# The gate's work one chunk in front, a three-piece end and a one-row load in an adaptive-norm FFN kernel

## The edit

In the up stage the gate's quantization, sigmoid and product of chunk n+1 are issued ahead of the eviction and the maxima of chunk n; the product of chunk 0 stands before the loop. The last chunk is evicted, measured and stored in three pieces (1024, 512 and 512 columns) in place of two halves. The row is found as well as the chunk: a maximum per partition over all chunks is transposed by TensorE into one PSUM row, and VectorE takes its largest entry and its place. SyncE then loads that row of both tensors, laid out as 16 partitions by 128, in place of the chunk in two halves. The flag takes the second largest row into account too. The first down chunk is prepared in four quarters, its products are ordered by quarter, and the filler is 13 matmuls, the transpose and 40 matmuls in place of 96 in a loop.

```diff
...
         prod = m_slot(4, CH, F32)
+        p_row, g_row, u_row, prod_row = [v[0:16, 0:CH // 16] for v in (p_top, g_top, u_top, prod)]
         uq.append(carve(wgf, 20480, CH, I16))
...
         halves = [slice(q * CH // 2, (q + 1) * CH // 2) for q in range(2)]
+        quarters = [slice(q * CH // 4, (q + 1) * CH // 4) for q in range(4)]
+        pieces = [halves[0], quarters[2], quarters[3]]
         pz, py, ptr = 0, [1, 2, 3], 4
         part_ps = psum[:, ptr:ptr + 4, :].rearrange("p (q a) n -> p q a n", q=2)
         part_ps = [part_ps[:, :, 0, :], part_ps[:, :, 1, 0:3 * P]]
+        row_ps = psum[0:1, 1, 0:P]
         z_bank, w_bank, x_bank, y_bank = [psum[:, 2 * n:2 * n + 2, :] for n in range(4)]
...
-            def up_chunk(n, m, uses, last):
-                store_raw(n, m, u_evac, up_scr, u_stored, uses)
+            def pass_gate(n):
                 sp.wait_ge(gg_ok, n + 1)
-                if not last:
-                    load_gate(n + 2, m % 2, gin_in)
-                sp.dma_start(g_scr[bass.ds(n, 1)].rearrange("a p n -> p (a n)"), gg[m % 2]).then_inc(gg_stored[m % 2], 16)
+                if n + 2 < NCH:
+                    load_gate(n + 2, n % 2, gin_in)
+                sp.dma_start(g_scr[n], gg[n % 2]).then_inc(gg_stored[n % 2], 16)
+            pass_gate(0)
             sp.wait_ge(wdn_out, 16 * NUH)
             for n in range(NCH - 1):
-                up_chunk(n, n % 2, n // 2, n == NCH - 2)
+                store_raw(n, n, u_evac, up_scr, u_stored, n // 2)
+                pass_gate(n + 1)
                 if n % 3 == 0 and n // 3 < NU:
...
             load_up(0)
-            sp.wait_ge(gg_ok, NCH)
-            sp.dma_start(g_scr[NCH - 1], gg[1]).then_inc(gg_stored[1], 16)
-            for q in range(2):
+            for q, v in enumerate(pieces):
                 sp.wait_ge(u_evac[1], NCH // 2 + q)
-                sp.dma_start(up_scr[NCH - 1][:, halves[q]], raw[1][:, halves[q]]).then_inc(u_stored[1], 16)
+                sp.dma_start(up_scr[NCH - 1][:, v], raw[1][:, v]).then_inc(u_stored[1], 16)
             for p in range(2):
-                sp.wait_ge(u_stored[p], 16 * (NCH // 2 + p))
+                sp.wait_ge(u_stored[p], 16 * (NCH // 2 + 2 * p))
                 sp.wait_ge(gg_stored[p], 16 * NCH // 2)
...
             sp.wait_ge(top_ok, 1)
-            at = sp.value_load(top_at[0:1, 0:1], min_val=0, max_val=NCH - 1)
-            for q in range(2):
-                for dst, scr in ((p_top, up_scr), (g_top, g_scr)):
-                    sp.dma_start(dst[:, halves[q]], scr[bass.ds(at, 1), :, halves[q]].rearrange("a p n -> p (a n)")).then_inc(top_in[q], 16)
+            at = sp.value_load(at_sb[0:1, 0:1], min_val=0, max_val=NCH * P - 1)
+            for dst, scr in ((p_row, up_scr), (g_row, g_scr)):
+                rows = scr.rearrange("n p (q c) -> (n p) q c", q=16)
+                sp.dma_start(dst, rows[bass.ds(at, 1)].rearrange("a q c -> (a q) c")).then_inc(top_in, 16)
             load_gate_product(1)
             load_up(1)
             sp.wait_ge(flag2_ok, 1)
             flag2 = sp.value_load(flag2_sb[0:1, 0:1], min_val=0, max_val=1)
             with sp.If(flag2 > 0):
                 with sp.Fori(0, NCH) as i:
-                    sp.wait_ge(d_prod, i + 2)
+                    sp.wait_ge(d_prod, i + 1)
                     load_top(i)
...
                 unit_sums(d)
+            pool.wait_ge(u_rmax, NCH)
             all_max(um_ok, 1, rmax[:, :], rall[:, :], uma_ok)
...
                 act.wait_ge(g_stored[p], 16 * NCH // 2)
-            def up_chunk(n, m, uses):
-                gate_sigmoid(n, m % 2, uses, gin_in, gq_ok, su_ok, gg_ok, sig_ok)
-                evac(n, m, uses, u_mm, u_red, u_stored, u_evac)
+            def magnitude(n, m, uses):
                 act.wait_ge(u_evac[m % 2], uses + 1)
                 wait(act, u_red[(m + 1) % 2], uses + m % 2)
                 nc.scalar.activation(up_abs, raw[m % 2], ACT.Abs).then_inc(up_abs_ok, 1)
-            def up_pair(i):
-                for m in range(6):
-                    up_chunk(6 * i + m, m, 3 * i + m // 2)
-                    if m % CPB == 2:
+            def sigmoid_of(n, m, uses):
+                gate_sigmoid(n, m % 2, uses, gin_in, gq_ok, su_ok, gg_ok, sig_ok)
+            def up_pair(i, chunks=6):
+                for m in range(chunks):
+                    at_start = isinstance(i, int) and i == 0 and m == 0
+                    if at_start:
+                        evac(0, 0, 0, u_mm, u_red, u_stored, u_evac)
+                    sigmoid_of(6 * i + m + 1, m + 1, 3 * i + (m + 1) // 2)
+                    if not at_start:
+                        evac(6 * i + m, m, 3 * i + m // 2, u_mm, u_red, u_stored, u_evac)
+                    magnitude(6 * i + m, m, 3 * i + m // 2)
+                    if m % CPB == 2 and chunks == 6:
                         upper_h(2 * i + m // CPB + 2, m // CPB)
+            sigmoid_of(0, 0, 0)
             up_pair(0)
             with act.Fori(1, B // 2 - 1) as i:
                 up_pair(i)
-            for m in range(5):
-                up_chunk(42 + m, m, 21 + m // 2)
-            gate_sigmoid(NCH - 1, 1, NCH // 2 - 1, gin_in, gq_ok, su_ok, gg_ok, sig_ok)
-            act.wait_ge(u_red[1], NCH // 2 - 1)
+            up_pair(B // 2 - 1, 5)
             act.wait_ge(u_stored[1], 16 * (NCH // 2 - 1))
-            act.wait_ge(u_red[0], NCH // 2)
-            for q, (products, count) in enumerate(((u_half_mm, NCH), (u_mm, NCH))):
+            for q, (products, count) in enumerate(((u_part_mm, 2 * NCH - 1), (u_part_mm, 2 * NCH), (u_mm, NCH))):
+                v = pieces[q]
                 act.wait_ge(products, count)
-                nc.scalar.activation(raw[1][:, halves[q]], half1[1][:, halves[q]], ACT.Copy).then_inc(u_evac[1], 1)
+                nc.scalar.activation(raw[1][:, v], half1[1][:, v], ACT.Copy).then_inc(u_evac[1], 1)
                 act.wait_ge(u_evac[1], NCH // 2 + q)
-                nc.scalar.activation(up_abs[:, halves[q]], raw[1][:, halves[q]], ACT.Abs).then_inc(up_abs_ok, 1)
+                if q == 0:
+                    act.wait_ge(u_red[0], NCH // 2)
+                nc.scalar.activation(up_abs[:, v], raw[1][:, v], ACT.Abs).then_inc(up_abs_ok, 1)
...
             quant_up(0)
-            for q in range(2):
-                act.wait_ge(top_in[q], 32)
-                nc.scalar.activation(u_top[:, halves[q]], p_top[:, halves[q]], ACT.Abs, scale=k("cu")).then_inc(d_uq, 1)
+            act.wait_ge(top_in, 32)
+            nc.scalar.activation(u_row, p_row, ACT.Abs, scale=K[0:16, names.index("cu"):names.index("cu") + 1]).then_inc(d_uq, 1)
             quant_up(1)
...
-            def up_chunk(n, m, uses):
+            def gate_product(n, m, uses):
                 h = m % 2
                 sig_u(n, sig_ok, su_ok)
                 wait(dve, gg_stored[h], 16 * uses)
                 V.scalar_tensor_tensor(gg[h], gq, k("cG"), su16, ALU.mult, ALU.mult).then_inc(gg_ok, 1)
                 dve.wait_ge(gg_ok, n + 1)
+            def up_maxima(n, m, uses):
+                h = m % 2
                 if isinstance(n, int):
...
-            def up_pair(i):
-                for u in range(2):
-                    for c in range(CPB):
-                        m = CPB * u + c
-                        up_chunk(6 * i + m, m, 3 * i + m // 2)
-                    lower_h(2 * i + u + 2, u)
+            def up_pair(i, chunks=6):
+                for m in range(chunks):
+                    gate_product(6 * i + m + 1, m + 1, 3 * i + (m + 1) // 2)
+                    up_maxima(6 * i + m, m, 3 * i + m // 2)
+                    if m % CPB == 2 and chunks == 6:
+                        lower_h(2 * i + m // CPB + 2, m // CPB)
+            V.memset(omax[:, NCH:NCH + 2], 0.0).then_inc(d_red, 1)
+            gate_product(0, 0, 0)
             up_pair(0)
             with dve.Fori(1, B // 2 - 1) as i:
                 up_pair(i)
-            for m in range(5):
-                up_chunk(42 + m, m, 21 + m // 2)
-            sig_u(NCH - 1, sig_ok, su_ok)
-            dve.wait_ge(gg_stored[1], 16 * (NCH // 2 - 1))
-            V.scalar_tensor_tensor(gg[1], gq, k("cG"), su16, ALU.mult, ALU.mult).then_inc(gg_ok, 1)
-            dve.wait_ge(gg_ok, NCH)
+            up_pair(B // 2 - 1, 5)
             dve.wait_ge(u_rmax, NCH - 1)
-            for q in range(2):
+            for q, v in enumerate(pieces):
                 dve.wait_ge(u_evac[1], NCH // 2 + q)
-                V.tensor_reduce(umax[:, NCH - 1 + q:NCH + q], raw[1][:, halves[q]], AX.X, ALU.max,
+                V.tensor_reduce(umax[:, NCH - 1 + q:NCH + q], raw[1][:, v], AX.X, ALU.max,
                                 apply_absolute_value=True)
                 dve.wait_ge(up_abs_ok, NCH + q)
-                V.tensor_tensor_reduce(up_abs[:, halves[q]], gg[1][:, halves[q]], up_abs[:, halves[q]], 1.0, 0.0,
+                V.tensor_tensor_reduce(up_abs[:, v], gg[1][:, v], up_abs[:, v], 1.0, 0.0,
```

(90 more changed lines are left out.)

## The program it belongs to

```python
def act_qdq(x):                      # one scale for the whole tensor
    scale = max(max(abs(x)) / 32767, 1e-12)
    return clip(round(x / scale), -32768, 32767) * scale

h = x                                # (16, 512, 512)
h = layernorm(h + relu(h @ Wd[ids] + bd) @ Wu[ids] + bu) * g[ids] + b[ids]
h = act_qdq(h)
up   = act_qdq(h @ lpbq(w_up).T)     # w_up, w_gate: (1536, 512), 4-bit blocks of 32
gate = act_qdq(h @ lpbq(w_gate).T)
sig  = round(sigmoid(gate) * 65536) / 65536
gate = act_qdq(gate * sig)
o    = act_qdq(gate * up)            # its scale needs max(abs(gate * up))
out  = x + o @ lpbq(w_down).T        # w_down: (512, 1536)
```

## The kernel as it stood

| | us |
|---|---|
| median of 3 runs | 1654.28 (1651.05 to 1655.6) |
| the profiled execution's own time | 1651.27 |
| its span | 1649.4 |
| TensorE busy in the span | 1605.7 (97%) |
| VectorE busy | 1368.7 (83%) |
| ScalarE busy | 977.1 (59%) |
| GpSimd busy | 215.3 (13%) |

### Profiler output for the unedited kernel

The page is one execution under the profiler, slowest core; times in us unless marked ns, Lnnn a source line. Parts: engine busy times, 40 slices in busy tenths (PEclk is TensorE's granted clock), DMA queues, the critical chain, the costliest instruction groups (busy, mean ns, idle before and its releaser), DMA issues.

```text
span 1649.4 us, 19646 instructions
## 1 busy us (share of the span) xinstructions
PE 1605.7 (97%) x7248; PEld 733.0 (44%) x7248; DVE 1368.7 (83%) x1486; ACT 977.1 (59%) x770; POOL 215.3 (13%) x153
## 2 busy tenths in 40 slices
PE   8888979999999999999999999999999999999999
PEld 3444434444444444444444444444444444444444
DVE  4986788898889988798888888888779989899972
ACT  3565566333333332687787787787567776777630
POOL 1043000000010100111211211100000211222121
PEclk9999999999999999999999999999999999999999
DMA  9662502552556676787777777777797666766611
GB/s 360 225 228 93 195 1 102 215 188 107 183 174 211 188 248 209 274 271 265 263 261 258 265 258 259 257 253 252 296 370 265 250 249 239 272 229 256 237 70 51
DMA packets 107582, 364.90 MB, mean 221 GB/s; under 512 B 11954, under 2 KB 18658, under 8 KB 88050
## 3 DMA queue, kind: packets, MB, share of 16 engines
q1 hardware_dynamic: 98786, 347.15, 59.8%
q10 hardware_dynamic: 8720, 16.78, 2.8%
HBM read 217.72 MB, written 146.17 MB: 221 GB/s over the span
## 4 chain that ended last, share of the span: by engine, by line
PE 79%; DVE 10%; ACT 5%; issue 3%; DMA 2%; POOL 1%; SPq 0%; DVEq 0%; ACTq 0%; POOLq 0%
PE psum L1727 10%; PE psum L1726 10%; PE psum L1725 10%; PE psum L1769 9%; PE psum L1771 9%; PE psum L1770 9%; PE psum L1838 6%; PE psum L1839 6%; PE psum L1840 6%; PE psum L1631 2%; PE psum L1646 2%; DVE wgs L1489 2%; DMA hmem<-up_scr 1%; ACT hmem L960 1%; POOL hmem L687 1%
## 5 line engine op out<-in xcount | busy, mean ns | idle before, releaser
L1725 PE MATMUL psum<-hmem 128*128 128x512 f16 x768 | 291.1, 379 | 0.0
L1726 PE MATMUL psum<-hmem 128*128 128x512 f16 x768 | 291.1, 379 | 0.0
L1727 PE MATMUL psum<-hmem 128*128 128x512 f16 x768 | 291.1, 379 | 0.0
L1769 PE MATMUL psum<-hmem,wgs 128*128 128x512 f16 x672 | 254.7, 379 | 3.9 <-DVE hmem L1261 3.0
L1770 PE MATMUL psum<-hmem,wgs 128*128 128x512 f16 x672 | 254.7, 379 | 0.0
L1771 PE MATMUL psum<-hmem,wgs 128*128 128x512 f16 x672 | 254.7, 379 | 0.0
L1838 PE MATMUL psum<-hmem 128*128 128x512 f16 x532 | 202.3, 380 | 6.1 <-ACT hmem L975 4.4
L1839 PE MATMUL psum<-hmem 128*128 128x512 f16 x532 | 202.3, 380 | 0.0
L1840 PE MATMUL psum<-hmem 128*128 128x512 f16 x532 | 202.2, 380 | 0.0
L1206 DVE CUSTOM_DVE_ANT_0 hmem<-psum,hmem 128x512 f32<-128x512 f32 x192 | 127.6, 688 | 39.7 <-PE psum L1771 37.3
L1395 DVE TENSOR_REDUCE umax<-hmem 128x2048 f32 (+1 forms) x47 | 107.5, 2286 | 52.1 <-ACT wgs L892 48.2
(11 more groups left out here) (202 smaller groups left out, 2653.8 us busy)
## 6 DMA issues: line engine op xcount, KB each, us to landing
gate_scr<-hmem SPq DMA_DIRECT2D x48, 1024.0 KB, 5.0
hmem<-gate_scr SPq DMA_DIRECT2D x48, 1024.0 KB, 7.1
hmem<-up_scr SPq DMA_DIRECT2D x48, 1024.0 KB, 6.4
up_scr<-hmem SPq DMA_DIRECT2D x47, 1024.0 KB, 4.6
hmem<-xT_in SPq DMA_DIRECT2D x16, 1024.0 KB, 5.5
hmem<-x_in SPq DMA_DIRECT2D x16, 1024.0 KB, 6.6
wgs<-g_scr SPq DMA_DIRECT2D x32, 512.0 KB, 7.2
hmem<-xT_in SPq DMA_DIRECT2D x32, 512.0 KB, 4.6
```

The lines of the kernel that those rows point to most:

```text
L1725: T.matmul(half[m % 2][:, o, :], hi, ah, start=(kt == 0), stop=False)
L1726: T.matmul(half[m % 2][:, o, :], hi, al, start=False, stop=False)
L1727: last = T.matmul(half[m % 2][:, o, :], lo, ah, start=False, stop=(kt == HK - 1))
L1769: T.matmul(bank[:, g, :], hi, mh, start=first, stop=False, skip_group_check=chained)
```

## A guess before measuring

TensorE was taken to pace the up stage, and the output's scale to hold back the down stage. Terms of 3.7 - 0.9 + 3.8 + 1.1 + 1.9 = 9.6 us, about 1.0 lost to quarters, left 8.6: 1645.5 us, range 1641 to 1650.

## On the chip

The edit saved 0.5% of the run time.

The changed kernel took 1644.76 us (median of 5 runs, 1643.82 to 1649.19) against 1654.28 us before (median of 5 runs, 1651.05 to 1656.02); the ratio is 0.995 with a 95% interval of 0.9933 to 0.9968, so 5 to 11 us less. The profiled execution took 1644.16 us with a span of 1642.4 us, 7.0 us less than the span before. The predicted 1645.5 us lies 0.7 us above the median, with 1641 to 1650 around it.

A forecast was written before the change was run, and what follows sets the result against it.

The forecast's parts named there:

- the path behind the scale: Start of the down stage: the chain runs through loads behind chunk 0's whole quantization, so 8.6 us reach the end.
- TensorE's start: Down stage: TensorE starts after a quarter, another 1.2 us earlier than its old start shifted with the scale.
- The up stage pays nothing: Up stage: TensorE sets the pace and the slot order stays, so the 47 earlier chunks gain and lose nothing.
- strongest risk: Up stage: eviction falls behind VectorE, TensorE loses 0.4 us in each of 48 chunks, 1664 us; slower had chance 0.04.
- The terms up to the scale: Turn to the down stage: 3.7 - 0.9 + 3.8 + 1.1 + 1.9 = 9.6 us earlier.
- reduction over partitions starts earlier: End of the up stage: with the last gate product done earlier, the reduction starts near 1168.8, 3.7 us gained.
- the row's number costs: Before the row's load: a transpose and three small VectorE steps are added, 0.9 us lost.
- fewer issues and a short load: Row's load: sixteen short pieces need about 2.5 us instead of 6.26, 3.8 us gained; two issues fewer give 1.1.
- magnitude, product, small steps: Behind the row's load: magnitude and product of one row instead of half a chunk, 1.9 us gained.
- scale earlier: Start of the down stage: the scale, before which the first quantization cannot start, comes 9.6 us earlier.
- Chunk 0 in quarters: Start of the down stage: in four pieces the first chunk's whole quantization ends about 1.0 us later.
- perhaps a little: First down matmuls: TensorE may escape the half clock, and perhaps a little of that reaches the end; no size given.

## Review

### Why the prediction was right, step by step

The prediction was that 8.6 us reach the end, at 1645.5 us. The kernel took 1644.76 us, 9.5 us less in the medians, 8.3 by the ratio (interval 5 to 11); in the profiles, counted from the last eviction of the up stage, the gain is 6.9 us. Direction, place and rough size were right; the path behind the scale was only half right. In what follows "the scale" is the moment when o's scale is known and the first chunk of the down stage, chunk 0, begins to be quantized.

**Main cause.** The end follows the loads of the first up chunks of the down stage. Through two buffers, on a DMA queue at 388 to 443 GB/s for most of the time, they feed ScalarE up to the ninth chunk, and in all eight profiled kernels (before, changed, and six variants of the changed one) the end came 430.1 to 431.6 us after the ninth chunk's quantization began. That began 6.6 us earlier: 52.80 us after the last up eviction before, 46.17 after. The loads of these chunks start 3.3 us earlier (the second is issued 7.75 us after the last eviction instead of 11.08), and 1.5 MB of the old chunk load no longer stand in front of them. When the changed kernel was given 1.5 MB of useless loads there, with scale and TensorE's start in place, it lost 3.6 us again. The Trainium skill, "DMA: Bandwidth & Descriptors", section "Anatomy of one DMA", adds bytes at 436 GB/s to a fixed cost, for DMAs issued from GpSimd; by that 1.5 MB are 3.4 us as an estimate, and this run, whose loads SyncE issues, agrees with 3.6. The earlier scale was needed as well: before, it was the scale's side that held these loads at the fifth, as told below.

**The up stage pays nothing.** The prediction left 47 chunks alone and named as its strongest risk that TensorE would lose 0.4 us in each of the 48. It waited 0.4 us in all 48 together.

**The terms up to the scale.** They were near, with one left out. Measured between the two profiles:

| step | predicted | measured |
|---|---|---|
| reduction over partitions starts earlier | 3.7 | 3.8 (6.28 to 2.51 us after the last eviction) |
| the row's number costs | -0.9 | -0.9 (known 1.97 us after the reduction's start, not 1.09) |
| SyncE waits for the last store | none | -1.0 (1170.65 to 1171.61) |
| fewer issues and a short load | 4.9 | 6.1 (from SyncE's start to data: 9.14 to 3.05) |
| magnitude, product, small steps | 1.9 | 1.1 (4.26 to 3.12) |
| scale earlier | 9.6 | 9.2 |

The step left out was the store: 256 KB of the last piece take 4.8 us to land, and the number of the row was known 1 us sooner. The load of 8 KB and 4 KB takes 1.5 and 1.6 us, where 2.5 had been estimated from 512 KB at 4.6.

**Chunk 0 in quarters.** The prediction took the end to follow the whole quantization of chunk 0, and charged the quarters 1.0 us. They cost about 1.4 us (5.1 us instead of 3.7). But with halves put back alone that quantization ended 1.6 us earlier and the end moved by 0.2 us, median 1644.86 against 1644.76. This is the step that failed: the end does not follow chunk 0 alone. The fifth up load has two conditions, that SyncE is through with what it issues behind chunk 0, and that ScalarE is through with the third up chunk; the later one counts. Their lines and the issue of the fifth load, before and after:

```profile
1189.13 2.00 ACT L925 ACTIVATE wgs<-hmem,K 128x2048 int16<-128x2048 f32 x1 [0.56 <-DMA hmem<-up_scr]
...
1191.13 0.95 SPq L574 DMA_DIRECT2D hmem<-xT_in  x2
1192.12 0.47 SPq L534 DMA_DIRECT2D hmem<-up_scr  x1
```

```profile
1182.41 2.00 ACT L940 ACTIVATE wgs<-hmem,K 128x2048 int16<-128x2048 f32 x1 [0.78 <-DMA hmem<-up_scr]
...
1183.28 1.07 SPq L582 DMA_DIRECT2D hmem<-xT_in  x2
1184.44 0.43 SPq L544 DMA_DIRECT2D hmem<-up_scr  x1
```

Before, SyncE was the later by 0.95 us (1192.08 against 1191.13), and the chain did go over chunk 0. After, the two are nearly level, 1184.35 and 1184.41 us: the loads' side is the later by 0.06 us, and what is taken from chunk 0 alone no longer moves the fifth load. Of 9.2 us at the scale, 7.7 were left at the end of chunk 0 (the quarters took the difference), 7.6 at the fifth load and 6.6 at the ninth chunk. The last 0.9 us went to the loads: the fifth, seventh and ninth took 23.8 us to land in all after (9.22, 8.20 and 6.36) and 22.8 us before (8.81, 8.56 and 5.47).

**TensorE's start.** It came 10.1 us earlier (counted from the last eviction) and at full clock, which saved another 1.6 us: eight matmuls began 0.43 us apart before, 0.22 us after. The prediction had it 10.8 us earlier, since it took 1.2 us from the first quarter, which measured 0.9; and it let "perhaps a little" of the clock reach the end, which no run shows. The gain is given back in waits; TensorE's waits from 1166 to 1300 us, before and after (in total, times, longest):

```profile
PE psum L1838 <- ACT hmem L975: 3.7, 1, 3.7
...
PE psum L1838 <- DVE hmem L1555: 1.9, 1, 1.9
PE psum L1838 <- DVE hmem L1537: 0.7, 1, 0.7
```

```profile
PE psum L1860 <- DVE hmem L1557: 5.4, 3, 3.0
PE psum L1860 <- ACT hmem L989: 3.7, 1, 3.7
PE psum L1860 <- DVE hmem L1575: 1.9, 1, 1.9
```

Waits for the block sums of VectorE grew from 0.7 to 5.4 us, and 10.1 + 1.6 - 4.7 gives 7.0 us, about what reached the end. The wait of 3.7 us for ScalarE ends 72.2 us after the ninth chunk's quantization begins, in all eight kernels, and behind it TensorE hardly waits: that is how the ninth chunk carries to the end. With 40 more filler matmuls TensorE started 6.7 us later, the waits for the block sums vanished, and the end came only 1.1 us later.

**What each part is worth.** With the chunk's load put back the kernel took 1651.89 us, ratio to before 1.0001 (0.999 to 1.0012): the gate in front and the pieces, with the quarters, gain nothing. Of the 3.8 us that the earlier maxima give, the wait for the last store takes 1.5, a longer load of the chunk 0.7 and the quarters 1.4. With the gate's work put back in its own chunk and the last chunk in halves, the row's load and the quarters kept, it took 1649.2 us, ratio 0.9982 (0.9972 to 0.9992): 2.1 us less than before from the last eviction on. Together it is 6.9 us. The parts do not add, since the fifth load needs both sides early, the scale's and the loads', and up to 1.5 us in these profiles hangs on how long TensorE runs at 1.2 GHz after the wait of 3.7 us that all of them have: 7 or 8 matmuls at half rate in five kernels, 13 or 14 in the other three, 1.4 to 1.7 us lost against 2.6 to 2.9. No run separates the gate in front from the three pieces.

**Luck in the number.** That the forecast lies 0.7 us from the median says more than the steps bear out. The profiles show 6.9 us, not 8.6: the terms up to the scale erred both ways (the store left out, the load shorter than thought) and nearly cancelled, and behind it 0.4 us more went to the quarters and 0.9 us to the loads. The median of the five runs before, 1654.28 us, also lies high: two later sets of the same kernel, one or both on another chip, have medians of 1652.21 us (27 runs) and 1651.75 us (14), 7.0 to 7.5 us above the changed kernel's, and the changed kernel with chunk 0 in halves, almost the same, gave a ratio of 0.9956, 7.3 us.

What stays open: whether more than the spread of the runs lies behind the 9.5 us of the first comparison against the 6.9 of the profiles; the kernel before ranged from 1647.9 to 1657.5 us over its runs. The landing of single loads, 1.3 us apart in two profiles with the same issues, and the different time at the lower clock after the same wait are not explained either.

### What to carry to other kernels

When a scalar that gates a stage is made to come earlier, look for the other stream that starts at the same point: here the loads for the stage, issued by the same engine behind the same waits, became the later of the two by less than 0.1 us, and the next 1.6 us cut on the scale's side moved the end by 0.2 us. Moving loads up helps only if nothing that must land sooner stands behind them: 1.5 MB issued ahead of the last stores cost 4.5 us. The Trainium skill, "DMA: Bandwidth & Descriptors", section "Rules for kernel authors", says to issue a DMA early and to wait for it late, so that it overlaps with compute; this run shows a case where that loses.

### What the runs showed of the hardware

DMA issues of the changed kernel from 1166 to 1220 us (issues, KB each, median us to landing):

```profile
up_scr<-hmem SPq DMA_DIRECT2D x1, 256.0 KB, 4.8
hmem<-up_scr SPq DMA_DIRECT2D x1, 8.0 KB, 1.5
hmem<-g_scr SPq DMA_DIRECT2D x1, 4.0 KB, 1.6
```

The store of the last piece, 256 KB, took as long to land as the 1 MB stores of the stage (4.7 us in the median), and the stores of this size took 9.4 us in the median behind 1.5 MB of loads. A load of 16 pieces of 512 bytes took 1.5 us, and 2.3 us in the run with the gate's work in its own chunk. After a wait of the same 3.7 us TensorE stayed at its lower level for different times: over the ten microseconds with most of it the granted clock was 0.83 in one kernel and 0.66 in another, 7 matmuls at half rate against 14.
